# Gain and shift of a norm folded into its projection, loads replaced by on-chip work, and the last stage in three parts

## What was changed

The gain and shift of the retention norm are multiplied into two copies of wo on POOL, each with a 257th column of its row sums; the projection runs on the centred, gated values, its result is multiplied by the inverse deviation behind it, and the 257th column carries the mean that centres the next norm. Loads of the transposed wh, of the own rows of ctx (twice), of the gain and shift spread over partitions, and of the identity are gone: they are made on the chip. A context whose own rows come first in each batch takes their place. The fourth part of down_w is loaded ahead of w1n. The last up matmuls come before the last transposes and downs; the third norm's inverse deviation is multiplied into the keys instead of the queries. In the last layer the hidden values are rounded, turned and copied in three parts, the last matmuls go part by part, and the quantized input is copied by two engines. There are fewer warm matmuls.

```diff
 WARM_CST = 2
 WARM_COPY = 2
-WARM_CTX = 5
-WARM_GN = 6
-WARM_LN = 6
+WARM_CTX = 3
+WARM_GN = 1
...
+        xne = sb("xne", [P, D + 1])
+        xn = xne[:, 0:D]
+        ident = sb("ident", [P, P])[:]
         cst = sb("cst", [P, C_END])
...
+        wog = sb("wog", [P, KD, D + 1])
+        wob = sb("wob", [P, KD, D + 1])
+        shift2 = sb("shift2", [P, D + 1])
...
         def _(sp):
             sp.dma_start(xres[:], x).then_inc(x_in, 16)
-            sp.dma_start(wht_s, wh_t).then_inc(wht_in, 16)
+            sp.dma_start(wh_s, wh).then_inc(wh_in, 16)
+            sp.dma_start(ctxt[:, 0, :], ctx_t[0:P, :]).then_inc(ctxt_in[0], 16)
+            sp.dma_start(ctxt[:, 1, :], ctx_t[P:2 * P, :]).then_inc(ctxt_in[1], 16)
...
             up_weights(0)
-            sp.dma_start(gn_s, gn).then_inc(gn_in, 16)
...
                 up_weights(k)
+            down_weights(3)
             sp.dma_start(w1n[:], w1).then_inc(w1_in, 16)
-            down_weights(3)
             down_weights(4)
-            sp.dma_start(keys[:], ctx_own).then_inc(keys_in, 16)
-            sp.dma_start(vals_t[:], ctx_own_t).then_inc(vals_in, 16)
             sp.dma_start(w2n[:], w2).then_inc(w2_in, 16)
...
+            link(nc.gpsimd.memset(ident, 1.0))
+            nc.gpsimd.affine_select(ident, ident, [[-1, P]], ALU.is_equal, 0.0, base=0, channel_multiplier=1).then_inc(ident_ready, 1)
...
+            for c in range(KD):
+                pool.wait_ge(ctxt_in[c], 16)
+                nc.gpsimd.tensor_copy(ctx_own[:, c, :].rearrange("p (b r) -> p b r", b=B),
+                                      ctxt[:, c, :].rearrange("p (b t) -> p b t", b=B)[:, :, 0:R]).then_inc(own_ready, 1)
+            pool.wait_ge(cst_in, 16)
+            pool.wait_ge(own_ready, KD)
+            nc.gpsimd.tensor_scalar(vals_t[:], ctx_own, gam3, 0.0, ALU.mult, ALU.add).then_inc(vals_scaled, 1)
+            pool.wait_ge(wo_mean, 2)
+            for dst, scale in ((wob, gn_beta), (wog, gn_gamma)):
+                for c in range(KD):
+                    nc.gpsimd.tensor_scalar(dst[:, c, 0:D], wo_s[:, c, :], scale[:, c:c + 1], dst[:, c, D:D + 1],
+                                            ALU.mult, ALU.add).then_inc(wo_scaled, 1)
             low_weights(0)
-            pool.wait_ge(w_relu, 1)
-            pool.wait_ge(gn_in, 16)
-            nc.gpsimd.tensor_tensor(wgam[:], wrel[:], gn_s[:, 0, :], ALU.mult).then_inc(w_scaled, 1)
-            nc.gpsimd.tensor_tensor(wbet[:], wrel[:], gn_s[:, 1, :], ALU.mult).then_inc(w_scaled, 1)
+            low_weights(1)
             inverse_deviation()
-            for k in range(1, 4):
+            low_weights(2)
+            inverse_deviation()
+            for k in range(3, UNITS):
                 low_weights(k)
-            inverse_deviation()
-            for k in range(4, UNITS):
-                low_weights(k)
...
             nc.vector.tensor_scalar(sco[:, 1, :], SC_PS[1], rstd[:, 0:1], None, ALU.mult).then_inc(scores_copied, 1)
+            dve.wait_ge(wo_in, 16)
+            link(nc.vector.tensor_reduce(wsum_o[:], wo_s, AX.X, ALU.add))
+            dve.wait_ge(cst_in, 16)
+            for dst, scale in ((wob, gn_beta), (wog, gn_gamma)):
...
+            dve.wait_ge(v_done, 7)
+            nc.vector.tensor_copy(val[:, 1, 2, :, :].rearrange("p s e -> p (s e)"), V_PS[1][1][:, 0:ST * HD]).then_inc(v_copied[1], 1)
             dve.wait_ge(o_done, 1)
             statistics(1, O_PS)
...
-                                                op0=ALU.subtract, op1=ALU.mult))
+            dve.wait_ge(w_relu, 1)
+            for c in range(KD):
+                cols = slice(c * P, (c + 1) * P)
+                nc.vector.scalar_tensor_tensor(out=wy[:, cols], in0=O_PS[:, cols], scalar=mv[:, 1, 0:1], in1=wrel[:, cols],
+                                               op0=ALU.subtract, op1=ALU.mult).then_inc(wy_ready, 1)
+            dve.wait_ge(wyt_done, 2)
+            nc.vector.tensor_copy(wyt[:, 1, :], WYT_PS[1]).then_inc(wyt_copied[1], 1)
+            dve.wait_ge(beta_done, 1)
+            dve.wait_ge(xn1_ready, 2)
+            link(nc.vector.tensor_tensor(shift2[:], BETA_PS, xne[:], ALU.add))
+            dve.wait_ge(proj_done, 1)
             dve.wait_ge(rstd_ready, 2)
-            nc.vector.scalar_tensor_tensor(out=wy[:], in0=GATED_PS, scalar=rstd[:, 1:2], in1=wbet[:],
-                                           op0=ALU.mult, op1=ALU.add).then_inc(wy_ready, 1)
-            dve.wait_ge(wyt_done, 1)
-            nc.vector.tensor_copy(wyt[:, 1, :], WYT_PS[1]).then_inc(wyt_copied, 1)
-            dve.wait_ge(proj_done, 1)
-            statistics(2, PROJ_PS)
-            centred(2, PROJ_PS).then_inc(xn2_ready, 1)
-            nc.vector.tensor_copy(xres[:], PROJ_PS).then_inc(x2_copied, 1)
+            nc.vector.scalar_tensor_tensor(out=xne[:], in0=PROJ_PS, scalar=rstd[:, 1:2], in1=shift2[:],
+                                           op0=ALU.mult, op1=ALU.add).then_inc(xn2_ready, 1)
+            dve.wait_ge(xn2_ready, 1)
+            statistics(2, xn)
             dve.wait_ge(x2_hi, 1)
             nc.vector.tensor_tensor(xt_lo[:].rearrange("p c q -> p (c q)"), XT_PS, xt_hi[:].rearrange("p c q -> p (c q)").bitcast(F32),
                                     ALU.subtract).then_inc(x2_lo, 1)
+            nc.vector.tensor_scalar(xres[:], xn, xne[:, D:D + 1], None, ALU.subtract).then_inc(x2_copied, 1)
             def gate_top():
...
-            for rows, s in zip(SCALE_GROUPS, (12, 14)):
...
             dve.wait_ge(down_done, UNITS)
...
             statistics(3, ACC)
-            weight_rows(PIECES[W1_PIECES + 1][2])
-            norm(3, ACC).then_inc(xn3_ready, 1)
+            centred(3, ACC).then_inc(xn3_ready, 1)
             dve.wait_ge(vstep, n[0])
             link(nc.vector.tensor_scalar(sw[:, R1:], sw_max[:, R1:, 0], 1.0 / QMAX, QEPS, ALU.mult, ALU.max))
             nc.vector.reciprocal(isw[:, R1:], sw[:, R1:]).then_inc(isw_low_ready, 1)
+            dve.wait_ge(rstd_ready, 4)
+            dve.wait_ge(keys_copied, 1)
+            nc.vector.tensor_scalar(keys[:], keys[:], rstd[:, 3:4], None, ALU.mult).then_inc(keys_scaled, 1)
             def half_maximum(b, q):
                 dve.wait_ge(s_done, 1 if (b, q) == (0, 0) else ST)
...
             dve.wait_ge(sw_turned, 1)
             nc.vector.tensor_copy(sw_rows[:], SWT_PS).then_inc(sw_copied, 1)
+            def scaled(b, q):
+                nc.vector.tensor_scalar(prob[:, b, q, :], prob[:, b, q, :], rsums[:, b, q:q + 1], None,
+                                        ALU.mult).then_inc(prob_ready[1], 1)
             inverse_sums(2)
-            probs_out(0)
+            dve.wait_ge(rsum_ready, 3)
+            scaled(2, 1)
             for q in range(ST):
                 dve.wait_ge(exp_done, ST * (B - 1) + q + 1)
                 link(nc.vector.reciprocal(rsums[:, B - 1, q:q + 1], sums[:, B - 1, q:q + 1]))
...
             link(nc.vector.reciprocal(sh[:, 4:5], sh[:, 3:4]))
-            for cols in (slice(0, HPART * P), slice(HPART * P, I4)):
+            for part in range(HPARTS):
+                cols = slice(part * 2 * P, min((part + 1) * 2 * P, I4))
                 nc.vector.tensor_scalar(hm[:, cols], h4[:, cols], sh[:, 4:5], MAGIC, ALU.mult, ALU.add).then_inc(hm_ready, 1)
-            dve.wait_ge(hm_turned, 2)
-            nc.vector.tensor_scalar(hqt[:, HPART:, :], HMT_PS[1][:, 0:(C4 - HPART) * P].rearrange("p (c q) -> p c q", q=P),
+            dve.wait_ge(hm_turned, HPARTS)
+            nc.vector.tensor_scalar(hqt[:, 4:6, :], HMT_PS[2][:, 0:2 * P].rearrange("p (c q) -> p c q", q=P),
                                     -MAGIC, None, ALU.add).then_inc(hq_copied[1], 1)
             for c in range(KD):
...
             high_weights(0)
             act.wait_ge(w_done, 1)
             nc.scalar.activation(wrel[:], W_PS, ACT.Relu, scale=rstd[:, 0:1]).then_inc(w_relu, 1)
-            for k in range(1, 3):
-                high_weights(k)
+            act.wait_ge(v_done, 8)
+            nc.scalar.copy(val[:, 1, 3, :, :].rearrange("p s e -> p (s e)"), LAST_V_PS).then_inc(v_copied[1], 1)
+            act.wait_ge(wrt_turned, 1)
+            nc.scalar.copy(wrt, WRT_PS.rearrange("p (h q) -> p h q", h=H1)).then_inc(wrt_copied, 1)
+            high_weights(1)
             act.wait_ge(wyt_done, 1)
-            nc.scalar.copy(wyt[:, 0, :], WYT_PS[0]).then_inc(wyt_copied, 1)
-            high_weights(3)
-            high_weights(4)
+            nc.scalar.copy(wyt[:, 0, :], WYT_PS[0]).then_inc(wyt_copied[0], 1)
+            high_weights(2)
             act.wait_ge(x2t_done, 1)
             nc.scalar.copy(xt_hi[:], XT_PS.rearrange("p (c q) -> p c q", c=KD)).then_inc(x2_hi, 1)
...
                 turned_weights(i)
             act.wait_ge(xq_turned, 1)
-            nc.scalar.activation(xqt[:], XQT_PS[:, 0:D].rearrange("p (c q) -> p c q", c=KD), ACT.Copy,
...
+            for h in range(H1):
+                last = nc.tensor.transpose(WHT_PS[:, h * HD:(h + 1) * HD], wh_s[:, h, :], ident)
```

(172 more changed lines are left out.)

104 lines of the change are left out of this document (50 added, 54 removed).

## What the kernel has to compute

```python
x = x + retention(layernorm(x), ctx)     # 2 heads of 128; A = max(|sum over batch of masked scores|, 1)
#   O = A @ V; Y = (O - mu)/sqrt(var + 1e-3)*gn_gamma + gn_beta; return relu(x @ wg) * Y @ wo
x = x + moe(layernorm(x))                # 16 experts of 176, top 6, and a shared one of 352 (swiglu)
x = x + gamma * cross_attention(layernorm(x), ctx)   # q = x, k = v = ctx, no weights, softmax over 256
x = x + int8_ffn(layernorm(x))           # rows of x, w_gate_up (1408x256), h, w_down (256x704) rounded
#   to 127 steps of their maximum; h = silu(gate) * up
# x, ctx: (4, 256, 256) float32; layernorm without gain or shift, eps 1e-5
```

## Baseline

| what | us |
|---|---|
| median of 3 runs | 84.84 (83.69 to 84.96) |
| the profiled execution's own time | 84.29 |
| its span on the slowest core (cores: 80.7 to 82.5) | 82.4 |
| busy: PE / DVE / ACT / POOL | 73.3 / 41.5 / 44.0 / 45.6 |
| POOL up_lo L439, one of 18 | 1.69 |
| first expert's up matmul starts / last down matmul ends | 23.08 / 57.66 |
| DVE xn L517, the third norm, starts / takes | 59.28 / 0.55 |
| bytes read from HBM | 15.43 MB |

### One profiled run, no edit

One profiled execution on the slowest core, in us unless ns is written; L12 is line 12 of the kernel. 1 busy time (PEld: TensorE's weight loads), 2 busy tenths in 40 slices (PEclk: granted clock), 3 DMA queues, 4 the chain that ended last, 5 costly groups with the idle time before them and its releaser, 6 DMA issues.

```text
span 82.4 us, 1399 instructions; the slowest of 8 cores (80.7 to 82.5 us)
## 1 busy us (share of the span) xinstructions
PE 73.3 (89%) x471; PEld 55.2 (67%) x471; DVE 41.5 (50%) x120; ACT 44.0 (53%) x97; POOL 45.6 (55%) x61
## 2 busy tenths in 40 slices
PE   4959999996979999999999979999996979999750
PEld 1154769962529999999999959986953738354430
DVE  1402002535163754733335399946969928398540
ACT  6001115571727999755556109763889898540200
POOL 3130000399999999999999971570386604232020
PEclk9999999999999999999999999999999999999996
DMA  1798999999999999999999972000000064000001
GB/s 29 117 232 255 334 271 321 328 291 327 288 342 326 308 330 344 293 317 399 346 274 322 271 310 118 11 0 8 0 0 0 3 245 168 0 0 0 8 0 64
DMA packets 5505, 15.66 MB, mean 190 GB/s; under 512 B 621, under 2 KB 1530, under 8 KB 5370
## 3 DMA queue, kind: packets, MB, share of 16 engines
q1 hardware_dynamic: 5498, 15.57, 60.2%
HBM read 15.43 MB, written 0.14 MB: 189 GB/s over the span
## 4 chain that ended last, share of the span: by engine, by line
PE 41%; DMA 28%; POOL 14%; DVE 8%; ACT 3%; issue 2%; SPq 1%; DVEq 0%
DMA down_w<-moe_down_dram 23%; POOL up_lo L439 10%; PE bank L862 6%; PE bank L982 5%; PE bank L995 5%; PE bank L895 5%; DMA arena<-wh_t_dram 5%; PE bank L960 4%; DVE arena L693 3%; ACT arena L823 2%; PE bank L1045 2%; PE bank L869 1%; PE bank L1109 1%; POOL rstd L432 1%; PE bank L1074 1%
## 5 line engine op out<-in xcount | busy, mean ns | idle before, releaser
L439 POOL TENSOR_TENSOR up_lo<-up_raw,up_hi 128x704 fp32r<-128x704 f32 (+1 forms) x18 | 29.9, 1691 | 10.8 <-ACT up_hi L731 10.8
L862 PE MATMUL bank<-zeros_b 128*128 128x512 bf16 x61 | 17.9, 422 | 1.2 <-DVE zeros_b L520 1.2
L982 PE MATMUL bank<-down_w,hid_t 128*128 128x256 f32 x50 | 13.6, 383 | 0.6 <-DMA down_w<-moe_down_dram 0.5
L731 ACT CAST up_hi<-up_raw 128x704 fp32r<-128x704 f32 (+1 forms) x18 | 13.8, 783 | 0.0
L960 PE MATMUL bank<-up_hi,xt_hi 128*128 128x352 f32 (+1 forms) x36 | 11.0, 386 | 0.5 <-ACT xt_hi L795 0.5
L806 ACT ACTIVATE sg<-bank,rstd 128x176 f32<-128x176 f32 x18 | 7.3, 412 | 7.1 <-PE bank L960 7.0
L589 DVE COPY hid_t<-bank 128x128 f32<-128x128 f32 (+1 forms) x18 | 6.1, 339 | 9.5 <-PE bank L972 9.3
L862 PEld LDWEIGHTS bank<-zeros_b 128*128 128x128 bf16 x61 | 6.5, 107 | 6.5 <-issue 1.3
L982 PEld LDWEIGHTS bank<-down_w,hid_t 128*128 128x128 f32 x50 | 8.3, 190 | 1.8 <-DVE hid_t L589 1.2
L960 PE MATMUL bank<-up_hi,xt_lo 128*128 128x352 f32 (+1 forms) x36 | 8.7, 324 | 0.0
L960 PE MATMUL bank<-up_lo,xt_hi 128*128 128x352 f32 (+1 forms) x36 | 8.7, 324 | 0.0
(11 more groups left out here) (157 smaller groups left out, 109.3 us busy)
## 6 DMA issues: line engine op xcount, KB each, us to landing
up_raw<-moe_up_dram SPq DMA_DIRECT2D x17, 352.0 KB, 13.6
down_w<-moe_down_dram SPq DMA_DIRECT2D x5, 640.0 KB, 17.7
w1n<-w_dram SPq DMA_DIRECT2D x1, 1408.0 KB, 17.3
arena<-ctx_t_dram SPq DMA_DIRECT2D x2, 512.0 KB, 6.7
sw_b<-sw_dram SPq DMA_DIRECT2D x1, 832.0 KB, 4.4
w2n<-w_dram SPq DMA_DIRECT2D x1, 704.0 KB, 19.6
up_raw<-moe_first_dram SPq DMA_DIRECT2D x1, 368.0 KB, 9.5
arena<-wg_dram SPq DMA_DIRECT2D x1, 256.0 KB, 7.5
```

Of the source, the lines that this page charges most:

```text
L439: nc.gpsimd.tensor_tensor(up_lo[:, k % WBUFS, 0:w], up_raw[:, k % RAWS, 0:w], up_hi[:, k % WBUFS, 0:w].bitcast(F32), ALU.subtract).then_in ...
L731: nc.scalar.copy(up_hi[:, k % WBUFS, 0:w], up_raw[:, k % RAWS, 0:w]).then_inc(w_hi, 1)
L862: mm(bank[b][:], zeros_b[:, 0:P], zeros_b[:], start=True, stop=True)
L982: last = mm(ACC, hid_t[:, e % HTS, o:o + P], down_w[:, j, :], start=False, stop=j == CH - 1)
```

## Forecast, written ahead of the run

Full DMA engines until about 50 us, then a serial chain, were taken to bound the kernel. Terms -3.2 - 0.2 - 0.2 - 0.4 - 0.1 = -4.1 us gave 80.8, leaned back to 81.1 us, range 79.2 to 83.4.

## Timing with the edit

Faster: a run takes 2.4% less time than it did.

The changed kernel takes 82.35 us (median of 11 runs), the kernel before 84.02 us in the same sets of runs, 1.7 us apart. Some executions of either kernel are slower than the rest, mostly with a lower granted clock on some cores; without them the ratio is 0.976 (95% interval 0.973 to 0.980), so about 2.0 us less, 2.4%. The profiled execution of the kernel after took 82.93 us.

What follows compares the result with a forecast made beforehand.

Steps and rivals of the forecast that it cites:

- The front: Norm statistics behind the attention matmuls to first up matmul: 6.7 us to about 4.3, 0.6 more elsewhere; first up 3 us earlier.
- two ups and six downs: Experts' work left behind DVE's wait for w1n: 6.6 us from about 47.5, down ending near 54.4 instead of 57.66, -3.2 us.
- Pace: Experts after the first up matmul: POOL's residuals, 1.69 us each, hold back part of the front's gain; no size given.
- The third norm: Norm after the last down: centring runs beside rstd, scaling the keys replaces the 0.55 us of xn; -0.2 us.
- The quantized input: Last stage: splitting the copy of the quantized input gives -0.1 us.
- The probabilities: Probabilities, after the third norm: -0.2 us.
- the last stage: Only a third of 1.16 us of last matmuls stays behind the last hidden copy, -0.7; outputs finishing together, +0.3 us.

## Looking back

### Why the direction was right and the gain half as large

**The main cause.** The change gains about 2.0 us (ratio 0.976; the plain medians are 84.02 and 82.35 us). What holds it there is the load of w1n, the last layer's up weights. DVE takes their row maxima between two experts' hidden values and stands at that place until they land; PE then runs out of hidden values. The change starts the first expert 2.8 us earlier in the median core (23.7 to 20.9 us), yet w1n is there at 45.4 us in both kernels, since the 448 KB of loads taken away ahead of it are replaced by 640 KB of down_w moved ahead of it. The last down matmul ends 9.39 or 9.40 us after DVE starts on w1n on seven of eight cores, and so 1.7 us earlier than before (56.5 to 54.9), not 3.2. With the removed loads put back alone, and the front untouched, w1n came 2.5 us later, the last down matmul 3.2 us later (on five cores 1.1 to 1.5 us of it from a fall of PE's clock behind the longer wait), and the kernel took 85.52 us, beside 84.67 for the kernel before. With the 640 KB of down_w ahead of w1n not loaded at all, six of eight cores did not wait, and the slowest core's last down matmul came at 54.3 us instead of 57.0. A kernel with the loads as they are and the row maxima at another place was not run.

By the Trainium skill (TensorE: Matmul & The Clock Gate, the table at its head) VectorE's queue is a strict FIFO. The trace agrees: on core 3 DVE's next hidden values start 0.87 us after the row maximum that waited, at 46.28 behind 45.41, though ACT's silu for them had ended at 45.5.

**The front** was forecast at 4.3 us from the norm's statistics to the first up matmul, from 6.7; it is 4.5. Both waits for POOL went, and the statistics start 0.7 us earlier in the median core (17.1 to 16.4), where 0.6 was said. So the first up matmul came 2.8 us earlier (3 was said), at 20.9 us. This step was right.

**The step that failed** was "two ups and six downs, 6.6 us from about 47.5, so down ends near 54.4: -3.2 us" (47.5 and 6.6 add up to 54.1). w1n was put at about 46 us, and in the median core it was there at 45.4. The work behind it was counted on PE; but it is DVE that sets it, with four row maxima of 0.5 to 0.9 us on the chain, hidden values and copies, 6.0 us, before the last 3.4 us of turns and downs. That is 9.4 us behind w1n, where the forecast had 8.4. And the forecast used one core, the slowest of the kernel before: w1n lands between 44.6 and 47.6 us on the eight cores of one execution of the changed kernel, and the time is the slowest core's, whose last down matmul ended at 57.0, only 0.7 us ahead of 57.66.

**Pace.** The forecast also took the pace from the first up matmul to be as before, with POOL's residuals holding back an unsized part of the gain. On the two cores of before that don't wait for w1n, first up to last down took 32.1 and 32.3 us; in the changed kernel it took 33.3 on the one core whose end w1n did not set, and 33.3 on the six cores that didn't wait when 640 KB of down_w were left out. So 1.0 to 1.2 us of the front's gain go there on such a core, in two parts. The first, about 0.5 us, is lost at the start: the front got shorter, but POOL's residuals did not come sooner. POOL starts the fourth one 0.75 us behind the first up matmul, PE waits 0.27 us for the fifth, and the sixth unit's up matmuls start 6.10 us after the first unit's instead of 5.56. With the first up matmul put 1.55 us later and two of ACT's casts ahead of it, the fourth residual started 0.76 us ahead of it, the 5.56 us were back, and the whole took 32.75 us. How much of this the casts gave and how much the delay, that run doesn't tell; the time of the first up matmul by itself does not matter, as every core of the other runs shows 6.1 to 6.2 us, though they start anywhere from 20.2 to 23.3 us.

The second part, about 0.5 us, is lost at the end, and to the last expert's up matmuls being moved forward: with these alone put back, a core that did not wait took 32.75 us with the loss at the start still in it. That is one core; the seven that waited for w1n were not changed by it.

**The third norm** was forecast at -0.2 us and gave nothing: 2.33 us from the last down matmul to the first scores, on every core of both kernels, and the same with the norm as before. DVE's part got 0.27 us shorter, but PE's 20 transposes of w1n, 2.2 us, and a matmul on zeros fill the time.

**The quantized input** in two copies was forecast at -0.1 us and gave 0.02: the gate matmuls start 0.99 us after its transposes (1.01 before), as DVE starts its half of the copy 0.18 us after ACT starts the other (68.23 and 68.05 us on core 3). The transposes themselves start 2.58 us after the last probability matmul (2.55 before); 14 weight transposes (1.68 us) and four matmuls on zeros (0.86 us) stand on the chain there now, and end within 0.1 us of DVE's own work.

**The probabilities and the last stage** were right in the main. From the first scores to the last probability matmul 7.96 us instead of 8.16, -0.2 as said. The last layer, from the first gate matmul to the end of the chain, 8.00 us instead of 8.58, so -0.6 where -0.4 was said; with the hidden values in two parts again, the time from the scores to the end grew by 0.59 us (21.75 to 22.34).

In sum 1.7 us at the last down matmul and 0.8 behind it, 2.5 in the median core, of which 2.0 are left in the kernel's time. The slowest core of eight counts, and it gained less: in the profiled executions the cores lie 3.0 us apart at the last down matmul, where they lay 1.8 apart before; in 11 executions of the changed kernel the cores' spans are 1.3 to 3.7 us apart (median 2.9), in 14 of the kernel before 1.1 to 4.3 (median 2.0). So the wider spread is likely, not shown.

The 82.35 us lie in the range of 79.2 to 83.4, 1.3 us above the forecast of 81.1, and that flatters the forecast. What was forecast is a gain of 3.7 us from 84.84, the median of three runs; over 11 runs the kernel before took 84.02, which alone brings the time 0.8 us nearer, and the gain was about 2.0.

### What to carry to other kernels

When a stage is pulled ahead, look for the transfer that ends nearest to its end: if it does not land earlier too, the gain turns into a wait. Count what is left behind that transfer on the engine that waits for it, and not on the busiest one, and do it on the core where it lands last. A step that stands in the middle of an in-order queue and waits for a load (here the row maxima between hidden values) holds everything behind it; and moving arithmetic off one engine's chain is worth nothing where another engine's filler work is as long.

### What the runs showed of the hardware

- Where DVE waited long for w1n, PE's clock fell on most cores. With the loads put back, five of eight cores had a granted clock of 0.98 over the span, lost in one stretch (0.50 from 51 to 54 us on core 6, after a PE gap of 3.04 us). The last down matmul then came 10.5 to 10.8 us after w1n instead of 9.39, so the fall cost 1.1 to 1.5 us on top of the wait. It was no matter of the gap's length alone: a core with a gap of 2.98 us kept its clock, and one whose gap ahead of it was 1.87 us lost it. By the Trainium skill (TensorE: Matmul & The Clock Gate, Part 1: The HAM clock gate) the array's clock has a state at 2.4 GHz and one at 1.2 GHz; the rows agree, with 1.00 and 0.50. The slowest core had a granted clock of 0.970 to 0.979 in 4 of the 11 executions of the changed kernel as well, and of 0.976 to 0.979 in 5 of 14 of the kernel before; where it fell in those is not on record.
- The same 1.4 MB load landed up to 3.0 us apart on the eight cores of one execution (44.6 to 47.6 us), with the clock at 0.99 or above on all of them, and its median landing moved by 2.5 us when 0.46 MB were put ahead of it and 0.26 MB behind it (by 2.0 to 2.3 us against two kernels with the same loads as the changed one, run on the same chip). At 322 GB/s the first alone is 1.4 us and both are 2.2 us; whether the load behind it counts was not tried.
